# Entry to the cross attention rearranged, nine heads summed by GpSimd and VectorE, linear attention masked by GpSimd and VectorE

**Profile.** One profiled execution on the slowest core, in us unless ns is written; L12 is line 12 of the kernel. 1 busy time (PEld: TensorE's weight loads), 2 busy tenths in 40 slices (PEclk: granted clock), 3 DMA queues, 4 the chain that ended last, 5 costly groups with the idle time before them and its releaser, 6 DMA issues.

```text
span 213.7 us, 5201 instructions
## 1 busy us (share of the span) xinstructions
PE 206.2 (96%) x1680; PEld 141.6 (66%) x1680; DVE 164.5 (77%) x378; ACT 152.1 (71%) x683; POOL 112.3 (53%) x168
## 2 busy tenths in 40 slices
PE   7999999999899899999999999999999999999995
PEld 6568973674896465566556556655666668778984
DVE  3385858569379989999999999999996476654754
ACT  2356166529689999999999999999997155375320
POOL 4770036300567689889897768787776160100000
PEclk9999999999999999999999999999999999999999
DMA  5945009955910354598799532421000000006910
GB/s 118 364 115 124 7 1 255 206 136 159 288 48 20 87 130 102 126 207 160 179 163 252 135 100 78 117 67 41 2 2 3 0 3 0 3 6 174 192 29 25
DMA packets 38488, 22.58 MB, mean 106 GB/s; under 512 B 4889, under 2 KB 37310, under 8 KB 38334
## 3 DMA queue, kind: packets, MB, share of 16 engines
q1 hardware_dynamic: 38318, 22.20, 42.7%
q10 hardware_dynamic: 144, 0.07, 0.1%
HBM read 17.63 MB, written 4.36 MB: 103 GB/s over the span
## 4 chain that ended last, share of the span: by engine, by line
PE 61%; ACT 20%; DMA 8%; issue 5%; DVE 2%; SPq 2%; POOL 1%; ACTq 0%; DVEq 0%
ACT arena L698 13%; PE PS L1341 10%; PE PS L1362 8%; PE PS L1348 7%; DMA big<-wscr 5%; ACT arena L689 4%; PE PS L1246 4%; PE PS L1146 3%; PE PS L1111 3%; PE PS L1089 3%; PE PS L1078 3%; PE PS L1506 2%; DMA cx<-in_ctx_dram 2%; PE PS L1432 2%; PE PS L1194 2%
## 5 line engine op out<-in xcount | busy, mean ns | idle before, releaser
L935 DVE TENSOR_REDUCE mD<-PS 128x4 fp32r<-128x512 f32 x128 | 82.8, 672 | 3.8 <-PE PS L1341 2.3
L698 ACT ACTIVATE arena<-PS 128x128 f32<-128x128 f32 x256 | 78.3, 461 | 0.0
L698 ACT ACTIVATION_READ_ACCUMULATOR arena<-PS 128x1 f32 x256 | 73.8, 394 | 0.0
L1341 PE MATMUL PS<-qst,kst 128*128 128x512 f32 x128 | 54.9, 433 | 1.2 <-ACT arena L698 1.0
L689 ACT ACTIVATE arena<-PS 128x512 f32<-128x512 f32 x64 | 49.0, 766 | 0.4 <-PE PS L1348 0.4
L529 POOL TENSOR_TENSOR half<-arena 128x512 f32<-128x512 f32 x31 | 39.8, 1283 | 13.7 <-ACT arena L689 13.4
L1348 PE MATMUL PS<-mD,minus_r 128*128 128x512 f32 x128 | 43.9, 382 | 0.3 <-DVE mD L935 0.3
L1341 PEld LDWEIGHTS PS<-qst,kst 128*128 128x128 f32 x128 | 23.8, 187 | 22.7 <-issue 8.9
L1362 PE MATMUL PS<-arena,vs 128*32 128x256 f32 x512 | 34.1, 385 | 0.1
L1348 PEld LDWEIGHTS PS<-mD,minus_r 128*128 128x128 f32 x128 | 24.0, 188 | 4.7 <-DVE mD L935 1.8
L438 POOL TENSOR_TENSOR rstd<-mv,mhalf 128x1 f32<-128x1 f32 x12 | 6.5, 552 | 34.9 <-DVE mv L763 34.8
(11 more groups left out here) (216 smaller groups left out, 328.5 us busy)
## 6 DMA issues: line engine op xcount, KB each, us to landing
kst<-kscr SPq DMA_DIRECT2D x64, 128.0 KB, 3.0
kscr<-khi SPq DMA_DIRECT2D x8, 256.0 KB, 3.4
kscr<-arena SPq DMA_DIRECT2D x8, 256.0 KB, 3.6
big<-wscr SPq DMA_DIRECT2D x2, 640.0 KB, 9.5
cx<-in_ctx_dram SPq DMA_DIRECT2D x4, 256.0 KB, 4.6
cx<-in_ctx_dram SPq DMA_DIRECT2D x1, 1024.0 KB, 7.1
big<-wscr SPq DMA_DIRECT2D x2, 256.0 KB, 4.4
wxq<-in_L_xattn_Wq_dram SPq DMA_DIRECT2D x4, 64.0 KB, 4.0
```

The source lines that it names most:

```text
L698: last = nc.scalar.activation(ex[:, t % TSLOTS, k % G, h, :], PS[:, k % SBANKS, T * h:T * h + T], ACT.Exp, scale=SCALE, accum_out=z[:, t % ...
L935: v.tensor_reduce(mD[:, k % MSLOTS, :], PS[:, k % SBANKS, :].rearrange("p (h t) -> p h t", h=GH), AX.X, ALU.max).then_inc(d_max_ready, 1)
L1341: mm(PS[:, k % SBANKS, :], kst[:, t // 2 % KPAIRS, G * (t % 2) + g, :], qst[:, t // NT, g, :, :].rearrange("p h t -> p (h t)"), start=True ...
```

**Old kernel.**

- time, median of 3 runs (lowest, highest): 214.47 us (214.26, 214.49)
- the profiled execution: its own time, its span: 215.5 us, 213.7 us
- granted TensorE clock, mean: 1.00 of full speed
- busy: PE, VectorE, ScalarE, GpSimd: 96%, 77%, 71%, 53%
- VectorE sum of folded exponentials, 128x256 elements, each: 410 ns, x31
- VectorE maxima, 128x512 elements, each: 672 ns, x128
- GpSimd first fold 128x512, second fold 128x256, scaling 128x128: 1283, 730, 408 ns
- GpSimd affine_select of 128x512 elements: 634 ns

**Computes.**

```python
x = x + _L0_xattn_ref(_layernorm(x), ctx_1024)          # one head, softmax over the context
x = x + _L0_attn_ref(_layernorm(x), ...)                # 16 heads of 8
x = x + _L0_ffn_ref(_layernorm(x), weight, bias)        # both operands rounded to an FP6 grid
x = x + _L1_xattn_ref(_layernorm(x), ctx_1024, ctx_1024, ...)
x = x + _L1_attn_ref(_layernorm(x), ...)                # causal linear attention
x = x + _L1_ffn_ref(_layernorm(x), ...)                 # 32 experts, 8 chosen, and a shared one

# in _L1_xattn_ref: 16 heads of 8, softmax over the QUERIES (axis 1), for each of 2048 keys
q = (queries @ Wq + bq).reshape(N, L, H, D)
k = (keys @ Wk + bk).reshape(N, S, H, D)
v = (values @ Wv + bv).reshape(N, S, H, D)
sm = jnp.einsum('nlhd,nshd->nlhs', q, k) / math.sqrt(D)
sm = jax.nn.softmax(sm, axis=1)
attn = jnp.einsum('nlhs,nshd->nlhd', sm, v).reshape(N, L, H * D)

# in _L1_attn_ref: features relu(q @ proj), relu(k @ proj) of 64 per head; each token attends to itself
# and to earlier ones with weight qf . kf, divided by the sum of those weights plus 1e-6
```

**Change tried.** It has three parts. (1) The entry to the second cross attention: the values' chunks move. The head groups are processed in the order 0, 2, 1, 3; values 5 to 7 are projected inside the loop's first three tiles and their bias is added by VectorE as it evicts them; the copy of the quantised rows' transpose goes from ScalarE to VectorE; the first maxima are taken between the queries' steps. (2) Nine heads, not eight, are summed by GpSimd and VectorE, so one of the eight activations of 128 elements in a tile has no accumulator. (3) The linear attention has no mask matmuls: ScalarE copies three blocks and GpSimd masks them with an affine_select, VectorE masks five, and the matmuls for the normaliser go in two halves, two heads of each group at a time, in another bank. The two residual matmuls of the first self attention follow its heads. Left out of the diff are semaphores' declarations and the removal of `future_r`.

```diff
@@ -40,6 +39,8 @@
 AHEAD = 3
 ALAG = 3
 SLAG = 2
+GROUP = [0, 2, 1, 3]
+SUMMED = 9
 KPAIRS = 3
 MSLOTS = 8
 CHUNKS = B * NT // 4
@@ -48,10 +49,12 @@
 GATES = 3
 W_LOADS = [(0, 2), (2, 6), (6, 16)]
 K_BANK = [5, 6, 4, 5, 6, 4, 5, 6]
-V_BIAS_TILES = [3, 6, 9, 12]
-V_BANK = [4, 5, 6, 4, 5, 4, 6, 7]
+V_BIAS_TILES = [3]
+V_BANK = [4, 5, 6, 4, 5, 7, 6, 7]
+V_LOOP = 5
 K_DVE = 2
 XNT_BANKS = [(6, 7), (0, 7), (0, 7), (4, 7), (2, 1)]
+POOL_BLOCKS = [(0, 0), (0, 1), (1, 0)]
 X_BANKS = {2: (2, 3), 3: (2, 3), 4: (2, 3), 5: (3, 7)}
 
 
@@ -152,9 +154,11 @@
         qsel = sb("qsel", [128, B, G, T], F32R)
         kst = sb("kst", [128, KPAIRS, 2 * G, 128], F32R)
         mD = sb("mD", [128, MSLOTS, GH], F32R)
-        half = sb("half", [128, 2, 2, GH, T // 2])
-        quart = sb("quart", [128, TSLOTS, 2, GH, T // 4])
+        ex_heads = arena[:, 0:ESLOTS * 8 * T].rearrange("p (n h t) -> p n h t", n=TSLOTS, h=H)
+        half = sb("half", [128, 2, SUMMED, T // 2])
+        quart = sb("quart", [128, TSLOTS, SUMMED, T // 4])
         z = sb("z", [128, TSLOTS, G, GH])
+        z_heads = z[:, :, :, :].rearrange("p n g h -> p n (g h)")
         rz = sb("rz", [128, TSLOTS, G, GH])
         vs = sb("vs", [128, TSLOTS, G, 32])
         otmp = sb("otmp", [128, GH, T])
@@ -399,6 +404,7 @@
                         rows = slice(32 * q + HD * j, 32 * q + HD * j + HD)
                         sp.dma_start(qst[rows, 1, :, j, :].bitcast(F32), qsel[rows, 1, :, :].bitcast(F32)).then_inc(d_queries_spread, 16)
                 if n == 6:
+                    sp.wait_ge(v_loop_ready, CHUNKS - V_LOOP)
                     sp.dma_start(wg[:, :, :], a["L1_ffn_Wg"].rearrange("e h i -> h e i")).then_inc(ld["moe"], 16)
                 if n == 8:
                     sp.dma_start(wu[:, :, :], a["L1_ffn_Wu"].rearrange("e h i -> h e i")).then_inc(ld["moe"], 16)
@@ -501,12 +504,12 @@
                 nc.gpsimd.tensor_tensor(rows, rows, rowb[:, RB_XV:RB_XV + 1, :].broadcast_to([128, 4, D]),
                                         ALU.add).then_inc(v_biased_ready, 1)
 
+            layer_norm(3)
             bias_values(0)
-            layer_norm(3)
             bias_values(1)
 
-            for g in range(G):
-                gp.wait_ge(d_q_parts_ready, g + 1)
+            for i, g in enumerate(GROUP):
+                gp.wait_ge(d_q_parts_ready, i + 1)
                 nc.gpsimd.tensor_scalar(qst[:, 0, g, 3, :], qsel[:, 0, g, :].bitcast(F32), mask4[:, 3:4], None,
                                         ALU.mult).then_inc(d_queries_pool_ready, 1)
 
@@ -515,8 +518,10 @@
 
             def scale_values(t):
                 gp.wait_ge(d_rsums_ready, t + 1)
-                if t % 4 == 0:
+                if t % 4 == 0 and t // 4 < V_LOOP:
                     gp.wait_ge(v_biased_ready, t // 4 + 1)
+                elif t % 4 == 0:
+                    gp.wait_ge(v_loop_ready, t // 4 - V_LOOP + 1)
                 if t >= TSLOTS:
                     gp.wait_ge(d_applied, t - TSLOTS + 1)
                 nc.gpsimd.tensor_tensor(vs[:, t % TSLOTS, :, :].rearrange("p g (h d) -> p (g h) d", h=GH),
@@ -526,28 +531,33 @@
 
             for t in range(TILES - 1):
                 gp.wait_ge(d_exp_ready, 2 * t + 2)
-                nc.gpsimd.tensor_tensor(half[:, t % 2, :, :, :], ex[:, t % TSLOTS, 0:G:2, :, 0:T // 2],
-                                        ex[:, t % TSLOTS, 0:G:2, :, T // 2:T], ALU.add).then_inc(d_halves_ready, 1)
...
                     scale_values(t - 1)
                 gp.wait_ge(d_halves_ready, t + 1)
                 if t >= TSLOTS:
                     gp.wait_ge(d_sums_ready, t - TSLOTS + 1)
-                nc.gpsimd.tensor_tensor(quart[:, t % TSLOTS, :, :, :], half[:, t % 2, :, :, 0:T // 4],
-                                        half[:, t % 2, :, :, T // 4:T // 2], ALU.add).then_inc(d_quarters_ready, 1)
+                nc.gpsimd.tensor_tensor(quart[:, t % TSLOTS, :, :], half[:, t % 2, :, 0:T // 4],
+                                        half[:, t % 2, :, T // 4:T // 2], ALU.add).then_inc(d_quarters_ready, 1)
                 if t in V_BIAS_TILES:
                     bias_values(4 + V_BIAS_TILES.index(t))
             scale_values(TILES - 2)
             scale_values(TILES - 1)
             layer_norm(4)
             mask_values(v0, e_v_ready, e_vmasked_ready)
+            for i, (ph, b) in enumerate(POOL_BLOCKS):
+                gp.wait_ge(e_copied_act_ready, i + 1)
+                nc.gpsimd.affine_select(out=pair_rows(b, 0, ph), in_=pair_rows(b, 0, ph), compare_op=ALU.is_ge, fill=0.0,
+                                        base=0, pattern=[[0, 4], [1, T]], channel_multiplier=-1).then_inc(e_masked_pool_ready, 1)
             layer_norm(5)
 
 
         @block.scalar
         def _(act):
-            def xnT_copy(k):
-                for b in range(B):
+            def xnT_copy(k, batches=range(B)):
+                for b in batches:
                     act.wait_ge(xnT_psum_ready, B * k + b + 1)
                     nc.scalar.copy(xnT[:, b, :], PS[:, XNT_BANKS[k][b], 0:T]).then_inc(xnT_ready, 1)
 
@@ -646,23 +656,19 @@
                 k_lo_act(k - 1)
             k_lo_act(CHUNKS - 1)
             v_copy(0)
-            act.wait_ge(c_xdT_psum_ready, 1)
-            nc.scalar.copy(xnT[:, :, :], PS[:, 7, 0:B * T].rearrange("p (b t) -> p b t", b=B)).then_inc(c_xdT_ready, 1)
-
-
-            for k in range(1, 3):
-                v_copy(k)
             xnT_copy(2)
-            v_copy(3)
+            v_copy(1)
             act.wait_ge(consts_dve_ready, 3)
 
-            def queries_high(g):
-                act.wait_ge(d_q_psum_ready, g + 1)
-                nc.scalar.activation(ehi[:, g, :], PS[:, g, 0:B * T], ACT.Identity, bias=vcol_odd[:, g:g + 1],
+            def queries_high(i):
+                g = GROUP[i]
+                act.wait_ge(d_q_psum_ready, i + 1)
+                nc.scalar.activation(ehi[:, g, :], PS[:, i, 0:B * T], ACT.Identity, bias=vcol_odd[:, g:g + 1],
                                      scale=oddq[:, 0:1]).then_inc(d_q_high_ready, 1)
 
-            def spread_queries(g):
-                act.wait_ge(d_q_parts_ready, g + 1)
+            def spread_queries(i):
+                g = GROUP[i]
+                act.wait_ge(d_q_parts_ready, i + 1)
                 nc.scalar.activation(qst[:, 0, g, 2, :], qsel[:, 0, g, :].bitcast(F32),
                                      ACT.Copy, scale=mask4[:, 2:3]).then_inc(d_queries_act_ready, 1)
 
@@ -672,11 +678,8 @@
             queries_high(2)
             spread_queries(1)
             queries_high(3)
-            spread_queries(2)
-            v_copy(4)
-            spread_queries(3)
-            for k in range(5, CHUNKS):
-                v_copy(k)
+            v_copy(2)
+            v_copy(3)
             for s in k_stored:
                 act.wait_ge(s, 16 * CHUNKS // 2)
 
@@ -686,22 +689,31 @@
                 if t >= TSLOTS:
                     act.wait_ge(d_applied, t - TSLOTS + 1)
                     act.wait_ge(d_quarters_ready, t - TSLOTS + 1)
-                nc.scalar.activation(ex[:, t % TSLOTS, k % G, :, :].rearrange("p h t -> p (h t)"), PS[:, k % SBANKS, :],
+                nc.scalar.activation(ex[:, t % TSLOTS, GROUP[k % G], :, :].rearrange("p h t -> p (h t)"), PS[:, k % SBANKS, :],
                                      ACT.Exp, scale=SCALE).then_inc(d_exp_ready, 1)
 
             def exps_heads(u):
                 t, k = u // 2, 2 * u + 1
+                g = GROUP[k % G]
                 act.wait_ge(d_shifted_ready, k + 1)
                 if t >= TSLOTS:
                     act.wait_ge(d_rsums_ready, t - TSLOTS + 1)
                 for h in range(GH):
-                    last = nc.scalar.activation(ex[:, t % TSLOTS, k % G, h, :], PS[:, k % SBANKS, T * h:T * h + T],
-                                                ACT.Exp, scale=SCALE,
-                                                accum_out=z[:, t % TSLOTS, k % G, h:h + 1])
+                    if GH * g + h < SUMMED:
+                        nc.scalar.activation(ex[:, t % TSLOTS, g, h, :], PS[:, k % SBANKS, T * h:T * h + T],
+                                             ACT.Exp, scale=SCALE)
+                    else:
+                        last = nc.scalar.activation(ex[:, t % TSLOTS, g, h, :], PS[:, k % SBANKS, T * h:T * h + T],
+                                                    ACT.Exp, scale=SCALE,
+                                                    accum_out=z[:, t % TSLOTS, g, h:h + 1])
                 last.then_inc(d_exp_sums_ready, 1)
 
             for u in range(UNITS):
                 exps(u)
+                if u == 0:
+                    spread_queries(2)
+                    v_copy(4)
+                    spread_queries(3)
                 exps_heads(u)
 
 
@@ -712,14 +724,13 @@
             for p in (0, 2, 1, 3):
                 act.wait_ge(e_feat_psum_ready, 4 * (p % 2) + 4)
```

(212 more changed lines are left out.)

9 lines of the change are left out of this document (removed).

**After the run.** The edit cost 0.96% of the run time.

The changed kernel takes 217.24 us (median of 5 runs, 217.09 to 217.66) against 214.49 us for the kernel before (5 runs). The ratio is 1.0096, with a 95% interval of 1.0059 to 1.0134: about 1% slower (1.3% by these two medians), where 1.7% faster was forecast. The profiled execution has a span of 215.9 us, 2.2 us more than before.

A forecast was written before the change was run, and what follows sets the result against it. Where the change acts, the prediction took ScalarE and VectorE together, not TensorE alone, to bound the kernel. Entry, loop and linear attention summed as 214.47 - 1.7 - 1.6 - 0.3 = 210.9 us, range 209.2 to 213.2.

The forecast's parts named there:

- the entry's net gain of 1.7 us: Entry to the second cross attention: first exponential about 3 us sooner, less work moved behind it; net 1.7 us gained.
- The first half: Entry, before the first exponential: queries about 1.5 us earlier and, with work leaving that space, the exponential about 3 us sooner.
- The second half: Entry, after the first exponential: a value copy and two query spreads cost 1.3 us; VectorE's three value additions take about 1.9.
- The strongest rival that the prediction named: Entry and loop: VectorE is the real limit, its extra 1.9 and 1 us add up; about 215.5 us, slower given 0.08.
- The loop's gain of 1.6 us: Steady loop: one fewer accumulator read saves ScalarE 3 us in 32 tiles; 0.05 us a tile credited, 1.6 us.
- The linear attention's 0.3 us: Linear attention without mask matmuls: two leave the path, but two reciprocals of 1.85 us keep the end; 0.3 us gained.
- the first pair of mask matmuls: Linear attention: two of the four mask matmuls, 0.67 us, fill a wait, so removing them saves nothing.
- The second pair: Linear attention: the other two of the four mask matmuls leave the path.
- VectorE's two reciprocals would keep the end: Linear attention: the two reciprocals of 1.85 us keep the end, so only 0.3 us of gain remains.

**Why the prediction was wrong.**

The kernel was forecast at 210.9 us, 3.6 us faster; it took 217.24 us, 2.75 us slower than the 214.49 before by medians, 1% slower by the ratio of the comparison. In one profiled execution of each, counted from a mark early in the kernel (a group of score matmuls of the first cross attention), the rearranged entry and the first four tiles lost 3.14 us, the rest of the loop gained 1.20 and the linear attention 0.82: 1.12 us slower together. The rest of the timed difference lies in the loads at the start and behind the linear attention, or between executions, and is not explained.

**The main cause.** Three chunks of the cross attention's values were moved into the loop's first tiles, and VectorE was to add their bias before the next tile's first maximum. (A tile is one turn of the loop: for each of four groups of heads TensorE writes scores, VectorE takes their maxima, TensorE subtracts them and ScalarE takes the exponential.) TensorE issues the second half of a chunk late in the tile, behind the third subtraction. So VectorE waited for the values, the first maximum waited for VectorE, the next subtraction for that maximum, and TensorE's next values for that subtraction. One turn of this ring took 4.02 us where a tile had taken 2.96. With only VectorE's three additions moved behind the next tile's second maximum, and the same work on every engine, the kernel took 213.96 us and was 0.6% faster than the kernel before instead of 1.0% slower; the tiles numbered 1 and 2 (the first is 0) fell from 4.02 and 4.14 to 2.86 and 2.92 us. VectorE's busy time between 66 and 78 us rose from 9.49 to 12.00 us.

The Trainium skill's page "PSUM — Partial Sum Buffer", section "Engine vs sequencer instructions", says that the queues of ScalarE, VectorE and GpSimd are strictly first in, first out. The trace agrees: in the changed kernel a group's scores started at 70.04 us and took 0.39, but VectorE stood idle for 0.94 us until the addition ahead of them in its list could start at 71.81, and took their maximum at 72.42.

**The step that failed: the entry's net gain of 1.7 us.** It was made of an earlier first exponential, worth 3 us, less 1.3 us for a value copy and two query copies of ScalarE that then follow it; VectorE's three value additions were put at 1.9 us of work, but the sum has no term for them. The first half was right: the queries came 1.55 us earlier, with 1.5 forecast, and the first exponential 2.7 us, counted from the common mark. (The chunks of values that leave the space before it are 5 to 7, not 4 to 6 as was read: chunk 4 is still projected ahead of the first subtraction.) The second half was priced as work alone, and no order of waits was followed. The first four tiles took 17.84 us instead of 11.99: 5.85 us lost, not 1.3. Moving the three additions recovers 3.3 of it, of which 0.6 is lost again in the tiles behind. Most of the other 2.5 us is in tile 0, 2.97 us long before, which takes 5.2 to 5.7 us in every variant with the new entry. There the third scores wait for a query copy that ScalarE holds behind its first exponential, and the fourth for a query that VectorE splits behind its second maximum. With that query copy put ahead of the first exponential tile 0 took 5.59 us, and with all of VectorE's query steps ahead of its maxima 5.70, against 5.71; both together were not tried, so what holds tile 0 is read from the timelines and not shown by a run.

So the rearranged entry, even without the ring, brings nothing: with the old entry and the other two parts the kernel took 213.84 us, with the new entry and the additions moved 213.96.

**The strongest rival that the prediction named** was a slower kernel of 215.5 us, because VectorE is all but full and its extra 2.9 us come on top. The direction was right and the mechanism was not: VectorE idled for a fifth of the first tiles, 2.51 of the 12 us from 66 to 78.

**The loop's gain of 1.6 us** from one fewer accumulator read and nine heads on VectorE's side was nearly right: from the fifth tile on the loop and its end took 88.67 us instead of 89.87, 1.2 us less, of which the change back to eight heads takes away 0.9. The forecast had ScalarE give back 0.10 us a tile, with VectorE's nearly full list letting 0.05 of it through. ScalarE's read is worth 0.08 us, the tile fell from about 3.04 to 2.99 us, and VectorE's busy share from 80 to 100 us rose from 19.23 to 19.70 of 20. Which engine holds the last hundredths of a tile is not shown. GpSimd's longer work did not slow VectorE's maxima: they take 670 ns with eight heads and with nine, while GpSimd's first fold grew from 1283 to 1418 ns. The Trainium skill's page "SBUF — State Buffer", section "Who interferes with whom", says that a VectorE instruction with at most one SBUF input, outside its two-port modes, does not contend with GpSimd; the unchanged 670 ns agree.

**The linear attention's 0.3 us** was too small: from its layer norm to the next it took 15.32 instead of 16.14 us, 0.82 less. That the first pair of mask matmuls filled a wait was right: the pair products start 6.18 us after its norm in both kernels. The second pair was on the path, as forecast, and the normaliser's matmuls start 0.95 us earlier without it, 9.96 instead of 10.91 us after the norm (0.67 had been read for the matmuls themselves). The step that failed here is that VectorE's two reciprocals would keep the end: they are no fixed end but follow those matmuls, and the last one ended 13.70 us after the norm instead of 14.29. The other 0.23 us came behind them.

**What to carry to other kernels.**

Work moved into the slack of a full loop has to be followed through each engine's list, not only through the sum of busy times: ask of the instruction put ahead of the loop's next step when its own input arrives, and whether that input waits for the same step. If it does, the two lists form a ring, and a place a little later can open it: here the same three additions, two maxima later, took 3.3 us off the first four tiles and added 0.6 us in the tiles behind. A first result that starts earlier is worth only what the stages behind it can take up; compare the start of a late tile, not of the first.

**What was not expected of the hardware.**

The tile of 2.99 us is not quite VectorE's limit. In the changed kernel between 85 and 115 us VectorE was busy for 29.54 us of 30, so it stood idle for the other 0.46, most of it about 0.04 us a tile ahead of a maximum that waited for its scores. Without that wait, its start-to-start times add up to 2.93 us: four maxima 2.41, one sum of 128x288 elements 0.36, one reciprocal 0.16. A VectorE that is never idle reads as 100% busy: 12.00 of 12 us from 66 to 78 us with the additions moved. A ScalarE activation of 128x128 elements costs 0.25 us start to start with an accumulator and 0.17 without.
